# A Mamba-like layer on eight cores: a second buffer for one load, one buffer fewer for two others

### What is the reference?

```python
xn = _layernorm(x)                      # x: (8, 4096, 1024)
# s = _L0_attn_ref(xn, ...):
xh = layernorm(xn) * ln_gamma + ln_beta
u, z = split(xh @ in_proj_w)            # 2048 columns each
u = silu(causal_conv4(u))
Bm = (u @ x_proj_w)[..., 16:]
delta = softplus(u @ dt_proj_w + dt_proj_b)
y = selective_scan(u, delta, -exp(A_log), Bm)   # 16 states per channel
y = (y + u * D_param) * silu(z)
s = y @ out_proj_w + xn
# the feed-forward part, on the same xn:
g = silu(tanh(((xn @ weight) @ aux_weight1) @ aux_weight2 + bias))
return x + s * g
```

### Which lines change?

The last stage has two `ybc` buffers in turn, each with a semaphore stream of its own. To make room in the same region, `th` moves to the region that holds `sg`, and `xres` and `outb` go from two buffers to one.

```diff
-        ybc = WK.a([128, NJ, TC4], BF16)
+        ybc2 = [WK.a([128, NJ, TC4], BF16) for _ in range(2)]
...
-        th = WK.a([128, NK, TC4], BF16)
+        th = WB.a([128, NK, TC4], BF16)
         sg = WB.a([128, NK, TC4], F32)
-        xres = [WK.a([128, D], F32) for _ in range(2)]
-        outb = [WK.a([128, D], F32) for _ in range(2)]
+        xres = [WK.a([128, D], F32) for _ in range(1)]
+        outb = [WK.a([128, D], F32) for _ in range(1)]
...
         for c in range(NC4):
             t0 = c * TC4
+            ybc = ybc2[c % 2]
             em.dma("sync", ybc[:], yb_sp[:, :, t0:t0 + TC4],
                    reads=[f"ybsp{c}.{j}" for j in range(NJ)],
-                   writes=["ybc"])
+                   writes=[f"ybc{c % 2}"], stream=f"ybc{c % 2}")
...
-                def mofn(h, bk=bk, wp=wp):
+                def mofn(h, bk=bk, wp=wp, ybc=ybc):
...
-                em.emit("tensor", mofn, reads=[f"wot{wp}", "ybc"],
+                em.emit("tensor", mofn, reads=[f"wot{wp}", f"ybc{c % 2}"],
                         writes=[f"bank{bk}"])
...
             for ti in range(4):
-                par = ti % 2
+                par = 0
```

### Where does the old version spend its time?

One profiled execution on the slowest core, in us unless ns is written; L12 is line 12 of the kernel. 1 busy time (PEld: TensorE's weight loads), 2 busy tenths in 40 slices (PEclk: granted clock), 3 DMA queues, 4 the chain that ended last, 5 costly groups with the idle time before them and its releaser, 6 DMA issues.

```text
span 8744.3 us, 37027 instructions; the slowest of 8 cores (8710.7 to 8744.3 us)
## 1 busy us (share of the span) xinstructions
PE 2672.6 (31%) x9539; PEld 1011.7 (12%) x9728; DVE 5087.9 (58%) x2606; ACT 1880.0 (21%) x1809; POOL 3245.2 (37%) x524
## 2 busy tenths in 40 slices
PE   2334351422222212222222222222222222236666
PEld 1112120211111100000000000000000000013233
DVE  2232422233333339898989999899999999910000
ACT  3222220111122222222221212222222222201111
POOL 0000000000000017444475444799999999910000
PEclk9667675766666655555555555555555555568778
DMA  4422224233333320000000000200000000023332
GB/s 126 133 78 94 78 73 107 33 45 48 48 48 48 39 96 17 19 17 19 17 19 17 19 21 6 72 12 24 17 19 24 15 22 24 3 70 106 106 90 84
DMA packets 368733, 427.63 MB, mean 49 GB/s; under 512 B 149904, under 2 KB 314128, under 8 KB 364304
## 3 DMA queue, kind: packets, MB, share of 16 engines
q1 hardware_dynamic: 222352, 263.73, 10.2%
q10 hardware_dynamic: 146176, 161.53, 9.1%
HBM read 263.70 MB, written 161.48 MB: 49 GB/s over the span
## 4 chain that ended last, share of the span: by engine, by line
DVE 37%; PE 17%; issue 13%; DMA 13%; POOL 10%; ACT 6%; ACTq 3%; SPq 1%; DVEq 1%; POOLq 0%
DVE work L626 27%; POOL work L617 9%; PE psf L415 5%; PE psf L559 4%; PE psf L725 4%; DMA bmrep_sp<-bsb 3%; DMA work<-wf_out 3%; ACTq L102 3%; PE psf L706 1%; DVE work L478 1%; DMA yb_sp<-work 1%; DVE work L516 1%; DVE work L526 1%; DVE work L521 1%; ACT work L474 1%
## 5 line engine op out<-in xcount | busy, mean ns | idle before, releaser
L617 POOL TENSOR_TENSOR work<-work,wrega 128x2048 bf16<-128x2048 bf16 x512 | 3181.8, 6235 | 4486.2 <-issue 3244.2
L639 PE MATMUL psf<-work,idb 128*128 128x512 bf16 x2007 | 943.0, 621 | 3589.4 <-DVE hstt L632 1728.3
L626 DVE TENSOR_TENSOR_SCAN work<-wregb,hstt,work 128x2048 bf16<-128x2048 f32 x128 | 1038.0, 8148 | 0.0
L626 DVE TENSOR_TENSOR_SCAN work<-wregb,work 128x2048 bf16<-128x2048 f32 x128 | 1022.7, 7990 | 11.7 <-issue 0.9
L626 DVE TENSOR_TENSOR_SCAN work<-work 128x2048 bf16<-128x2048 f32 x128 | 971.7, 7591 | 94.6 <-ACT wregb L613 43.0
L613 ACT ACTIVATE work<-work,aneg 128x2048 f32<-128x2048 bf16 x256 | 508.5, 1998 | 2239.6 <-DVE work L657 1225.1
L626 DVE TENSOR_TENSOR_SCAN work<-work,hstt 128x2048 bf16<-128x2048 f32 x128 | 933.4, 7331 | 46.1 <-ACT work L613 41.8
L613 ACT ACTIVATE wregb<-work,aneg 128x2048 f32<-128x2048 bf16 x256 | 508.5, 1998 | 1202.7 <-DVE work L626 1189.2
L639 PEld LDWEIGHTS psf<-work,idb 128*128 128x128 bf16 x2048 | 223.7, 127 | 4305.5 <-issue 4305.5
L559 PE MATMUL psf<-work,wrega 128*128 128x512 bf16 x2006 | 458.9, 389 | 390.4 <-ACT wregb L567 194.4
L321 DVE TENSOR_TENSOR work<-work 128x1024 f32<-128x1024 f32 x64 | 78.2, 1221 | 716.6 <-DMA work<-x_tm 713.2
(11 more groups left out here) (63 smaller groups left out, 2452.2 us busy)
## 6 DMA issues: line engine op xcount, KB each, us to landing
work<-x_tm SPq DMA_DIRECT2D x64, 512.0 KB, 5.4
work<-wf_out SPq DMA_DIRECT2D x64, 512.0 KB, 4.4
wregb<-w_in SPq DMA_DIRECT2D x16, 1024.0 KB, 6.2
wregb<-w_dt SPq DMA_DIRECT2D x16, 1024.0 KB, 7.9
sz_sp<-work ACTq DMA_DIRECT2D x128, 128.0 KB, 1.7
up_sp<-work ACTq DMA_DIRECT2D x8, 2048.0 KB, 11.9
u_sp<-work ACTq DMA_DIRECT2D x8, 2048.0 KB, 15.1
bmrep_sp<-bsb ACTq DMA_DIRECT2D x128, 128.0 KB, 15.5
```

Of the source, the lines that this page charges most:

```text
L617: h.tensor_tensor(pbf[sp][:], wj[jp][:], brep[:, s, :], ALU.mult),
L626: h.tensor_tensor_scan(hb[hp][:], dab[sp][:], pbf[sp][:], init, ALU.mult, ALU.add),
L639: ins = h.matmul(bankf(q), idb[:], hb[hp][:, q * 512:(q + 1) * 512], start=(s == 0), stop=False)
```

### How long did it take before?

| | |
|---|---|
| time, two runs | 8746.28 and 8862.58 us (median 8804.43) |
| profiled execution, its time | 8745.86 us |
| profiled execution, its span | 8744.3 us |
| cores, shortest and longest span | 8710.7 and 8744.3 us |
| busy: DVE, POOL, PE, ACT | 58%, 37%, 31%, 21% of the span |
| last stage | roughly the last 1000 us |

### What happened to the run time?

Slower: a run takes 0.82% more time than it did.

The changed kernel takes 8824.6 us (median of 16 runs, 8809.78 to 8910.46), the kernel before 8774.67 us (median of 15, 8741.09 to 8862.58). The ratio is 1.0082, with a 95% interval of 1.0057 to 1.0108; it leaves out runs in which one die was over 1% longer at a lower clock, and it isn't the quotient of the two medians, which is 1.0057. Of about 8750 us that ratio is 72 us. The profiled execution of the changed kernel has spans of 8788.1 to 8821.0 us, at a mean granted clock of 0.602 to 0.604; before it was 8710.7 to 8744.3 us at 0.602 to 0.605. So the clock over the whole span is no part of the difference.

The account below looks back on a forecast made before the run. The last stage's seams were taken as set by the four adds, each waiting for a store: 8 x 11.4 = 91 us on 8746 us, giving 8840 us, range 8795 to 8925 us; within 2%: 0.93.

Parts of the forecast that it names:

- the longer wait: Last stage, the adds: each waits for the previous add's store, 6.13 us, rather than the residual load, 5.4 us.
- seam: Last stage, between two chunks: TensorE idles, its first output-projection matmul coming after 13.72 us, released by a weight load.
- a wait that nobody ended last on: Seam, ybc's load: its old readers were done far earlier, so the second buffer cannot start it before the last residual load.
- eight places: Last stage: seven seams and the tail after the last chunk, each about 11.4 us later, 91 us in all.
- the step: Last stage, add to add: 1.23 + 0.13 + 6.13 = 7.49 us; three steps 22.5 us in place of 11.0.
- load and store would take twice as long once they alternate: Slower case, last stage: step of 13.6 us, 30 us more at eight places, about 8985 us; over 2% slower: 0.06.
- an early ybc: Faster case, seams: second buffer lets ybc land early, some 13 us off at seven seams, near 8655 us.

### Why was the prediction right, and where its sizes were off?

**The main cause is the single xres and outb, by way of SyncE's order.** The prediction said that with one buffer each, the add of a tile waits for the store of the tile before it, and that the next chunk's loads, which stand behind the fourth residual load on SyncE, go out later by that. Measured: with these two buffers cut and nothing else changed, the stretch from the first add of a chunk to the next chunk's first output-projection add took 39.47 us, as in the changed kernel (39.34), where it was 30.32, and the kernel was slower by a ratio of 1.0105 (1.0075 to 1.0134); with both given back, the rest of the change kept, the time was that of the kernel before (ratio 1.0001, 0.9976 to 1.0027). Seven such stretches, 9.0 us longer each, and 9.2 us more in the four adds at the end of the last chunk make 72 us, the whole of the measured 0.82%. The forecast of 8840 us, slower but within 2%, has 8824.6 us against it, inside its range of 8795 to 8925. That the two lie only 15 us apart is in part luck: the forecast put the cost at 91 us where it was 72, and started from 8746 us, among the fastest times of the kernel before, whose median came to 8774.67 us.

**It is the order that costs, not the adds.** With two xres and one outb the four adds were as late as in the changed kernel (21.57 us from first to fourth, 20.68 there), but the last residual load waits for the second add and not for the third, and the stretch fell to 32.36 us. The Trainium skill says, on the page DMA: Bandwidth & Descriptors, section Anatomy of one DMA (written for GpSimd's path), that DMA engines do not wait on semaphores: a wait takes place on the issuing sequencer, ahead of the dispatch. The traces agree: in one seam of the kernel before and in one of the changed kernel, ybc's load was issued 0.44 us after the end of the add that the last residual load waits for (the second add in the kernel before, ending at 8117.19 us; the third in the changed kernel, at 8154.83 us), though its buffer had long been free: in the kernel before, the last matmuls that read it began at 8050.15 and took 3.61 us. Those matmuls and the second add of the kernel before, followed by the load:

```profile
8050.15 3.61 PE L706 MATMUL psf<-work 128*128 128x512 bf16 x16 [0.77 <-DMA work<-wf_out]
...
8115.96 1.23 DVE L772 TENSOR_TENSOR work<-psf,work 128x1024 f32<-128x1024 f32 x1 [2.33 <-PE psf L764]
...
8117.63 0.52 SPq L102 DMA_DIRECT2D work<-yb_sp  x1
```

**The store was called the longer wait; it is, by little.** In the changed kernel a store ended all 24 late waits (142.0 us). With two outb and one xres the residual load ended all 24 (134.1 us), and the stretch from the first to the fourth add fell by 1.2 us only, from 20.68 to 19.51 us. Giving back one of the two buffers leaves the adds about as late as they are.

**The second ybc buffer removes a wait that nobody ended last on: right.** With the next load put ahead of the residual loads, the stretch fell from 30.32 to 24.33 us with two ybc buffers, and to the same 24.33 us with one. The place in the queue counts, the buffer doesn't. The Trainium skill's Best Practices (Trainium Kernel Development and Optimization) say to double-buffer for performance, so that DMA and compute overlap. For xres and outb the runs agree, 9 us at each of eight places; for ybc they don't, since its readers end before the feed-forward matmuls begin, and the load can overlap those from one buffer.

**What was mis-sized is the step.** The forecast was 11.4 us at each of eight places, 91 us in all; measured were 9.0 and 9.2 us, 72 us. Two parts of it failed:

- The step from add to add was put at 7.49 us, with a store of 6.13 us that had been read beside two residual loads and a second store. Beside one residual load and no second store, stores ended sooner: the three steps took 20.68 us in the mean, 6.89 us a step. The loads of the next chunk went out 10.4 us later (16.14 after 5.78), not 11.4.
- The loads themselves were taken to last as long as ever. From the issue of xnc's load to the next chunk's first output-projection add it took 23.20 us, where it had been 24.54: they landed 1.3 us sooner. 10.4 less 1.3 is the 9.0 of the trace. Fewer transfers ran beside them, which is the likely reason, but no run shows it by itself.

The Trainium skill's fit for one DMA (same page and section, 2.0 us and bytes over 436 GB/s, made for GpSimd's path) would give, as an estimate, 3.2 us for the 512 KB of a store; the trace's median is 5.9 us, and the trace decides.

**The two ways to be wrong.** That load and store would take twice as long once they alternate was the opposite of what came; from issue to landing a store took 5.9 us (median) where it had taken 6.3, a residual load 5.3 where it had taken 5.5. That an early ybc would save some 13 us per seam was more than twice too much: loaded early, ybc saved 6.0 us, since xnc's load and the first weight slice still have to land.

### What carries over to other kernels?

Before a second buffer is paid for, look at what stands in front of its load on the engine that issues it: a load in program order behind one that waits is as late as that wait, however free its buffer is. Here the place in the queue was worth 6.0 us per chunk and the buffer nothing, while the two buffers given up for it cost 9 us per chunk. Where two waits lie side by side, as a store that frees one buffer and a load that fills another, mending one of them shows little; what the trace names as the end of a wait is only the longer of several, so price the next one too.

### What did the runs show of the hardware that was not expected?

- Transfers of the same size took different times in different company: ybc's 2 MB landed in 13.7 us (median) in the kernel before and in 11.1 us in the changed one, in which fewer residual loads and stores were under way. With two outb and one xres it was 11.8 to 12.5 us on the eight cores. That the company is the cause is likely, but not shown by itself.
- In a few executions some cores were granted a lower clock in the last stage, next to each other: in the run with two ybc buffers and the early load, cores 2 and 3 had 0.73 and 0.72 as a mean from 7860 to 8700 us, cores 0 and 1 0.85. A chunk outside its seam took 101.5 and 102.2 us on the former, 91.5 and 92.0 us on the latter (99.4 and 99.2 us on cores 4 and 5). With the early load and one buffer it was cores 2 and 3 again (99.7 and 100.3 us, 91.4 to 92.6 us elsewhere), but with the early load undone and all buffers doubled it was cores 4 and 5 (97.4 and 98.3 us). In the profiled execution with two ybc buffers core 2 was the slowest, at 8775.6 us, so there such a core took part of the 42 us that the shorter seams gave. Why these cores stays open.
